# Loading three adapter chunks as two half transfers, each with its own wait

## The chip, the core and the metric

The kernel runs on one core of one Trainium2 chip. The metric is device time in microseconds for one execution, the median of several. The core's engines work side by side and meet at semaphores: TensorE (PE) multiplies, VectorE (DVE) and ScalarE (ACT) convert and add, SyncE (SP) issues nearly all transfers, GpSimd (POOL) a few late ones.

## The reference

The input x is 8 batches of 128 tokens by 512 features, float32. With `ids` and `labels` one integer per batch:

```python
y = einsum('bsi,boi->bso', x, L0_cond_weight[ids])          # an adapter of 512x512 per batch
x = x + einsum('bsi,oi->bso', y, wd * block_scale) + bias0  # wd is scaled in blocks of 128x128
c = einsum('bsi,oi->bso', x, w1) + bias1 + 0.5 * lora(x, labels)
coeffs = softmax(mean_s(c) @ Wq.T @ keys.T / sqrt(128))
x = x + c @ worg.T + sum_e coeffs[e] * (c @ down[e]) @ up[e]
```

## The kernel before

All weights pass through eight staging buffers in SBUF, `staged[0..7]`, 512 KB each (128 partitions by 1024 float32). A 512x512 weight is two such chunks, and a chunk holds two k tiles of 512 columns (`CK = 2`). The list `stream` gives the order in which SP issues chunks. The first eight are: chunks 0 and 1 of batch 0's adapter, 2 and 3 of batch 1's, 4 (first half of batch 2's adapter), 5 (first half of wd), 6 (second half of batch 2's adapter), 7 (second half of wd). Each of them has a buffer of its own, so none of them waits; chunk 8 and those after it reuse a buffer and wait until its contents have been used. In front of the first chunk of batches 1, 2, 3 and on, SP issues that batch's x (256 KB). After chunk 7 it reads the later adapter numbers from memory, and then goes on with batch 3's x and chunk 8.

Stage A multiplies x by the adapter. For batches 0 to 2 it is "direct": PE takes float32 x and float32 staged weights as they are, one logical matmul per k tile, which the profile shows as two records of 128x512 (L719). For the later batches ACT and DVE first split each number into a high and a low part, and PE makes three passes (L691 to L693). `turn_y` (L737) transposes a batch's result: ACT copies it out of PSUM (L342), PE transposes it, ACT rounds it to `y_hi` (L349), DVE subtracts to get `y_lo` (L482).

Stage F multiplies y by the scaled wd. For that DVE scales the two k tiles of chunk 5 (L497), ACT rounds each (L335), DVE forms the low parts (L482). The orders of ACT and DVE are written out by hand. DVE's order at the start is

```python
split_y(0)
scale_wd(0)
scale_wd(1)
split_wd(0)
split_wd(1)
split_y(1)
scale_wd(2)
```

and PE's is batch 0; batch 1 with `turn_y(0)` in the middle; batch 2 with `turn_y(1)` in the middle; then `stage_f0_first`, the first part of stage F, which begins with

```python
pe.wait_ge(y_lo, HB // 2)
for c in range(CHUNKS):
    pe.wait_ge(wd_lo, CK * (c + 1))
```

so it needs `split_y(0)` and `split_y(1)` from DVE, then the low parts of wd chunk by chunk. All later stages follow on PE in a fixed order.

Of the kernel before, what the change touches and what calls it, by code (L numbers as in the profile page):

```python
# [43 lines left out]
def adaln_ffn_program(nc, xT, adapter_ids, labels, w0, wd, wd_scale, bias0, w1, bias1,  # L44
                      lora_a, lora_bT, worg, down, up, keysT, wqT, out):
    B, _, KT, S = xT.shape
    N_ADAPT, _, WCOLS = w0.shape
    FEAT = WCOLS // KT
    N_LABEL, _, _, R = lora_a.shape
# [12 lines left out]
    CK = 2  # L62
    CHUNKS = KT // CK
    CCOLS = CK * FEAT
    STAGES = 8
# [13 lines left out]
    stream += chunks_of(("worg", 0), ("down", 0), ("up", 0))  # L79
    chunk_no = {key: n for n, key in enumerate(stream)}  # L80
    assert DIRECT * CHUNKS + CHUNKS == STAGES

    def is_direct(key):
        return key[0] == "w0" and key[1] < DIRECT
# [23 lines left out]
    with ExitStack() as ctx:  # L108
        def sb(name, shape, dt=F32):
            return ctx.enter_context(nc.sbuf_tensor(name, shape, dt))  # L110

        def sem(name):
            return ctx.enter_context(nc.semaphore(name))
# [5 lines left out]
        staged = [sb(f"staged{i}", [P, CCOLS]) for i in range(STAGES)]  # L119
# [54 lines left out]
        coeff_ps = misc_bank[:, 32:32 + KT * B].rearrange("p (t b) -> p t b", b=B)  # L174

        stage_in = [sem(f"stage_in{i}") for i in range(STAGES)]
        x_in = [sem(f"x_in{b}") for b in range(B)]
        lora_a_in = [sem(f"lora_a_in{b}") for b in range(B)]
        small_in = {n: sem(f"{n}_in") for n in ("scale", "bias0", "bias1", "wq", "keys")}
# [47 lines left out]
        def half_x1(h, m):  # L227
            return x1[:, HB * h:HB * (h + 1), m, :]


        @block.sync
        def _(sp):
            sources = {"wd": wd, "w1": w1, "worg": worg, "down": down, "up": up}

            def wait_consumed(key):
                if is_direct(key):
                    sp.wait_ge(a_done, CHUNKS * key[1] + key[2] + 1)
                elif key[0] == "wd":
                    sp.wait_ge(wd_lo, CK * (key[2] + 1))
                else:  # L240
                    sp.wait_ge(w_lo, splits_to[key])

            def load_x(b):
                sp.dma_start(x1[:, b, :, :], xT[b]).then_inc(x_in[b], 16)  # L244

            def load_chunk(n, adapter):
                kind, b, c = stream[n]
                src = sources[kind] if kind != "w0" else w0[bass.ds(adapter, 1)].rearrange("a p n -> (a p) n")
                sp.dma_start(staged[n % STAGES][:, :], src[:, c * CCOLS:(c + 1) * CCOLS])\  # L249
                  .then_inc(stage_in[n % STAGES], 16)  # L250

            def read_adapters(b0, b1):

                return nc.values_load_multi_w_load_instructions(  # L254
                    adapter_ids[0:1, b0:b1], engines=[mybir.EngineType.SP],
                    skip_runtime_bounds_check_because="each is checked by s_assert_within ahead of its first use")[1]

            adapters = list(read_adapters(0, EARLY))
            for n in range(len(stream)):
                kind, b, c = stream[n]  # L260
                if kind == "w0" and c == 0:
                    adapter = nc.s_assert_within(adapters[b], 0, N_ADAPT - 1)  # L262
                    if b >= 1:
                        load_x(b)
                if n >= STAGES:
                    wait_consumed(stream[n - STAGES])
                load_chunk(n, adapter if kind == "w0" else None)
                if n == STAGES - 1:
                    adapters += read_adapters(EARLY, B)
            for h in range(HALVES):  # L270
                for n, (m, _, b0, b1) in enumerate(out_tiles[h], tiles_before[h]):
                    sp.wait_ge(out_ready, n + 1)
                    sp.dma_start(out[h, m, :, b0:b1, :], half_x1(h, m)[:, b0:b1, :]).then_inc(out_stored[n], 16)
            for stored in out_stored:
                sp.wait_ge(stored, 16)
# [27 lines left out]
        def _(act):  # L303
# [10 lines left out]

            def split_weight(kind, b, c):
                n = chunk_no[kind, b, c]
                act.wait_ge(stage_in[n % STAGES], 16 * (n // STAGES + 1))
                src = staged[n % STAGES][:, :].rearrange("p (k n) -> p k n", k=CK)
                if kind == "w0":
                    j = CHUNKS * b + c  # L320
                    if j >= CHUNKS * DIRECT + W0_SLOTS:
                        act.wait_ge(a_done, j - W0_SLOTS + 1)
                    nc.scalar.activation(w0_pair[j % W0_SLOTS][0][:, :, :], src, ACT.Copy).then_inc(w_hi, 1)
                    return
                if kind == "up":
                    act.wait_ge(group_done, group_no["F", 1, KT - 1] + 1)
                if kind in ("down", "worg"):
                    act.wait_ge(a_done, CHUNKS * B)
                hi = resident[kind][0]
                nc.scalar.activation(hi[:, c * CK:(c + 1) * CK, :], src, ACT.Copy).then_inc(w_hi, 1)  # L330
# [91 lines left out]
            split_wd(3)  # L422
            split_x(3)
            split_weight("w0", 3, 0)
            split_weight("w0", 3, 1)
            split_y(2)
            split_x(4)
            split_weight("w0", 4, 0)
            split_weight("w0", 4, 1)
            copy_y(3)  # L430
# [49 lines left out]
        def _(dve):  # L480
# [8 lines left out]
            def scale_wd(k):  # L489

                n = chunk_no["wd", 0, k // CK]
                if k == 0:
                    dve.wait_ge(small_in["scale"], 16)
                if k % CK == 0:
                    dve.wait_ge(stage_in[n % STAGES], 16 * (n // STAGES + 1))
                blocks = staged[n % STAGES][:, k % CK * FEAT:(k % CK + 1) * FEAT].rearrange("p (m n) -> p m n", m=KT)
                nc.vector.tensor_tensor(blocks, blocks, scale_sb[:, :, k:k + 1].to_broadcast([P, KT, P]), ALU.mult)\  # L497
                    .then_inc(wd_scaled, 1)
# [115 lines left out]
            nc.vector.memset(zeros[:, :], 0.0).then_inc(zeros_ready, 1)  # L614
# [7 lines that stand above are left out]
            scale_wd(3)  # L622
            split_wd(2)
# [63 lines left out]
        def _(pe):  # L687
            def three_passes(acc, stationary, moving, first=False, last=False):

                (s_hi, s_lo), (m_hi, m_lo) = stationary, moving  # L690
                nc.tensor.matmul(acc, s_hi, m_hi, start=first, stop=False)  # L691
                nc.tensor.matmul(acc, s_hi, m_lo, start=False, stop=False)  # L692
                return nc.tensor.matmul(acc, s_lo, m_hi, start=False, stop=last)  # L693
# [7 lines left out]
            def acts_tile(two, k):  # L701
                return parts(two, slice(None), k, slice(None))

            def stage_a(b, c, meanwhile=None):

                n, j = chunk_no["w0", b, c], CHUNKS * b + c
                direct = is_direct(stream[n])
                if c == 0 and b >= 2:
                    pe.wait_ge(y_copied, b - 1)
                if direct:  # L710
                    pe.wait_ge(x_in[b], 16)
                    pe.wait_ge(stage_in[n % STAGES], 16 * (n // STAGES + 1))
                else:
                    pe.wait_ge(x_lo, b - DIRECT + 1)
                    pe.wait_ge(w_lo, splits_to["w0", b, c])
                for kk in range(CK):
                    k = c * CK + kk
                    if direct:
                        last = nc.tensor.matmul(y_bank[b % 2][:, :], x1[:, b, k, :],  # L719
                                                staged[n % STAGES][:, kk * FEAT:(kk + 1) * FEAT],  # L720
                                                start=k == 0, stop=k == KT - 1)
                    else:
                        last = three_passes(y_bank[b % 2][:, :], acts_tile(x_pair[b % 2], k),
                                            acts_tile(w0_pair[j % W0_SLOTS], kk), k == 0, k == KT - 1)
                    if meanwhile and kk == CK - 1:
                        meanwhile()
                last.then_inc(a_done, 1)
# [151 lines left out]
            def stage_a_and_turn(b):  # L879
                stage_a(b, 0, lambda: turn_y(b - 1))  # L880
                stage_a(b, 1)
# [78 lines left out]
```

## Time and profile before

| what | us |
|---|---|
| median of three runs | 159.67 |
| lowest and highest run | 159.40 and 159.76 |
| the profiled execution, its own time | 159.25 |
| its span, from the first to the last instruction | 157.6 |

The profile is of one execution, so its rows are set against its own time, 159.25 us, of which 1.65 us lie outside the span. PE is busy for 151.4 us of the span, DVE for 77.0, ACT for 58.3. All times in rows count from the start of the span.

### The profile page before, as it was taken

What the parts mean: (1) busy time and instruction counts of PE and PEld (TensorE: products, weight loads), DVE (VectorE), ACT (ScalarE), POOL (GpSimd) and SP (SyncE); (2) the same over time, 40 slices, a digit from 0 to 9 for tenths busy, and PEclk for the clock granted to TensorE, in tenths of its full rate; (3) what the DMA queues carried; (4) which work ended last, traced back from release to release, by engine and by line L of the source; (5) the groups of instructions that cost most, each with busy time, mean ns of one, the idle gap of its engine ahead of it and who ended that gap; (6) DMA issues with size and microseconds to landing.
All of it is one profiled execution on the core that took longest, in us unless ns stands there. A gap on an engine that the chain in (4) does not pass through costs nothing.

```text
span 157.6 us, 2104 instructions
## 1 busy us (share of the span) xinstructions
PE 151.4 (96%) x780; PEld 125.9 (80%) x780; DVE 77.0 (49%) x137; ACT 58.3 (37%) x111; POOL 8.5 (5%) x24
## 2 busy tenths in 40 slices
PE   6689999999999999999999999999999999999992
PEld 6535499889898888998889788778888888889892
DVE  0001799589997975756850364427344413000221
ACT  3002598496879526422901612036443200000000
POOL 2000002162240000000000000000000000000000
PEclk9999999999999999999999999999999999999999
DMA  2899999999977000000000000000000042200224
GB/s 70 271 330 421 408 403 405 397 399 308 402 221 244 0 0 0 4 0 0 0 0 0 4 0 0 0 0 0 4 0 0 0 125 75 67 4 0 67 67 133
DMA packets 10074, 19.03 MB, mean 121 GB/s; under 512 B 1360, under 2 KB 5456, under 8 KB 10064
## 3 DMA queue, kind: packets, MB, share of 16 engines
q1 hardware_dynamic: 8992, 17.57, 31.1%
q0 software_dynamic: 496, 1.05, 2.2%
q10 hardware_dynamic: 576, 0.27, 0.6%
q8 instruction: 6, 0.10, 0.3%
q14 instruction: 4, 0.03, 0.1%
HBM read 16.79 MB, written 2.10 MB: 120 GB/s over the span
## 4 chain that ended last, share of the span: by engine, by line
PE 91%; DMA 4%; SPq 2%; issue 1%; DVE 0%
PE bank L691 27%; PE bank L692 26%; PE bank L693 26%; PE bank L719 5%; DMA staged<-w 4%; PE bank L807 2%; PE bank L737 2%; PE bank L823 1%; SPq L254 1%; SPq L249 1%; PE bank L862 1%; PE bank L875 0%; DVE x L611 0%; SPq L262 0%; SPq L244 0%
## 5 line engine op out<-in xcount | busy, mean ns | idle before, releaser
L611 DVE TENSOR_TENSOR x<-bank,x 128x512 f32<-128x512 f32 (+1 forms) x9 | 5.7, 632 | 25.4 <-PE bank L693 25.4
L691 PE MATMUL bank<-y_hi,wd_hi 128*128 128x256 f32 (+1 forms) x60 | 17.8, 297 | 0.0
L692 PE MATMUL bank<-y_lo,wd_hi 128*128 128x256 f32 (+1 forms) x60 | 17.4, 290 | 0.0
L693 PE MATMUL bank<-y_hi,wd_lo 128*128 128x256 f32 (+1 forms) x60 | 17.4, 289 | 0.0
L719 PE MATMUL bank<-staged,x 128*128 128x512 f32 x24 | 11.1, 598 | 2.1 <-DMA staged<-w 2.1
L482 DVE TENSOR_TENSOR y_lo<-bank,y_hi 128x512 fp32r<-128x512 f32 x8 | 5.5, 684 | 14.5 <-ACT y_hi L349 14.5
L692 PE MATMUL bank<-x1s_lo,w_hi 128*128 128x512 f32 x32 | 12.5, 390 | 0.0
L691 PE MATMUL bank<-x1s_hi,w_hi 128*128 128x512 f32 x32 | 12.5, 390 | 0.0
L691 PEld LDWEIGHTS bank<-y_hi,wd_hi 128*128 128x128 f32 x60 | 11.4, 190 | 1.3 <-DVE y_lo L482 1.1
L693 PE MATMUL bank<-x1s_hi,w_lo 128*128 128x512 f32 x32 | 12.5, 389 | 0.0
L693 PEld LDWEIGHTS bank<-y_hi,wd_lo 128*128 128x128 f32 x60 | 11.4, 191 | 0.2
L692 PEld LDWEIGHTS bank<-y_lo,wd_hi 128*128 128x128 f32 x60 | 11.4, 191 | 0.2
L482 DVE TENSOR_TENSOR worg_lo<-staged,worg_hi 128x1024 fp32r<-128x1024 f32 x8 | 9.7, 1223 | 2.2 <-ACT worg_hi L330 1.3
L719 PEld LDWEIGHTS bank<-staged,x 128*128 128x128 f32 x24 | 4.2, 190 | 7.0 <-issue 7.0
L342 ACT ACTIVATE y_tok<-bank 128x512 f32<-128x512 f32 x8 | 4.8, 597 | 13.2 <-PE bank L719 9.6
L357 ACT ACTIVATE x1s_hi<-x 128x512 fp32r<-128x512 f32 x8 | 5.0, 630 | 9.8 <-DVE x L528 8.4
L602 DVE SCALAR_TENSOR_TENSOR c_lo<-bank,coeffs,c_hi 128x128 fp32r<-128x128 f32 x16 | 4.5, 344 | 6.4 <-ACT c_hi L410 6.4
L482 DVE TENSOR_TENSOR down_lo<-staged,down_hi 128x1024 fp32r<-128x1024 f32 x6 | 7.1, 1218 | 0.3 <-ACT down_hi L330 0.3
L693 PEld LDWEIGHTS bank<-x1s_hi,w_lo 128*128 128x128 f32 x32 | 6.0, 188 | 1.3
L692 PEld LDWEIGHTS bank<-x1s_lo,w_hi 128*128 128x128 f32 x32 | 6.0, 188 | 1.2
L692 PE MATMUL bank<-c_lo,wd_hi 128*128 128x512 f32 (+1 forms) x20 | 6.9, 347 | 0.0
L691 PE MATMUL bank<-c_hi,wd_hi 128*128 128x512 f32 (+1 forms) x20 | 6.9, 347 | 0.0
(116 smaller groups left out, 351.0 us busy)
## 6 DMA issues: line engine op xcount, KB each, us to landing
staged<-w SPq DMA_DIRECT2D x18, 512.0 KB, 9.1
x<-xT SPq DMA_DIRECT2D x7, 256.0 KB, 7.8
out<-x SPq DMA_DIRECT2D x7, 256.0 KB, 2.6
staged<-wd SPq DMA_DIRECT2D x2, 512.0 KB, 9.6
staged<-worg SPq DMA_DIRECT2D x2, 512.0 KB, 8.1
staged<-down SPq DMA_DIRECT2D x2, 512.0 KB, 7.8
staged<-up SPq DMA_DIRECT2D x2, 512.0 KB, 4.2
lora_a_sb<-lora_a POOLq DMA_DIRECT2D x8, 64.0 KB, 5.2
```

What stands on the lines that cost most here:

```text
L249: sp.dma_start(staged[n % STAGES][:, :], src[:, c * CCOLS:(c + 1) * CCOLS])\
L342: nc.scalar.activation(y_tok[b % 2][:, :], y_bank[b % 2][:, :], ACT.Copy).then_inc(y_copied, 1)
L357: nc.scalar.activation(by_batch(x1_pair[0][:, m, :]), half_x1(h, m), ACT.Copy).then_inc(f_hi, 1)
L482: return nc.vector.tensor_tensor(out_lo, value, f32(hi), ALU.subtract)
L602: last = nc.vector.scalar_tensor_tensor(h_of[h][1][:, t, cols], bank[group_bank[g]][:, cols], coeffs[:, t, HB * h + b:HB * h + b + 1], f32 ...
L611: nc.vector.tensor_tensor(x1_tile, by_batch(bank[at][:, :])[:, b0:b1, :], x1_tile, ALU.add)\
L691: nc.tensor.matmul(acc, s_hi, m_hi, start=first, stop=False)
L692: nc.tensor.matmul(acc, s_hi, m_lo, start=False, stop=False)
L693: return nc.tensor.matmul(acc, s_lo, m_hi, start=False, stop=last)
L719: last = nc.tensor.matmul(y_bank[b % 2][:, :], x1[:, b, k, :], staged[n % STAGES][:, kk * FEAT:(kk + 1) * FEAT], start=k == 0, stop=k == K ...
L737: last = nc.tensor.transpose(t_bank[:, k * P:(k + 1) * P], y_tok[b % 2][:, k * P:(k + 1) * P], ident[:, :])
L807: last = nc.tensor.matmul(misc_bank[:, cols], a_tile, part[:, k, cols], start=k == 0 and part is x1_pair[0], stop=k == KT - 1 and part is ...
```

## The change

Chunks 0, 2 and 6 (the first chunk of batch 0's adapter, the first of batch 1's, the second of batch 2's) are each issued as two transfers of 256 KB, one per k tile, each with a semaphore of its own. Stage A no longer waits for the whole of such a chunk, but for each half ahead of its k tile. The waits for later contents of the same buffers count one transfer less. Transfers of the other chunks stay as they were.

```diff
+    IN_HALVES = [chunk_no["w0", 0, 0], chunk_no["w0", 1, 0], chunk_no["w0", 2, 1]]
+
+    def loads_through(n):
+
+        return sum(q % STAGES == n % STAGES and q not in IN_HALVES for q in range(n + 1))
...
+        half_in = {n: [sem(f"half_in{n}_{kk}") for kk in range(CK)] for n in IN_HALVES}
...
             def load_chunk(n, adapter):
...
+                if n in IN_HALVES:
+                    for kk, arrived in enumerate(half_in[n]):
+                        at = c * CCOLS + kk * FEAT
+                        sp.dma_start(staged[n % STAGES][:, kk * FEAT:(kk + 1) * FEAT], src[:, at:at + FEAT])\
+                          .then_inc(arrived, 16)
+                    return
                 sp.dma_start(staged[n % STAGES][:, :], src[:, c * CCOLS:(c + 1) * CCOLS])\
                   .then_inc(stage_in[n % STAGES], 16)
...
-                act.wait_ge(stage_in[n % STAGES], 16 * (n // STAGES + 1))
+                act.wait_ge(stage_in[n % STAGES], 16 * loads_through(n))
...
-                    dve.wait_ge(stage_in[n % STAGES], 16 * (n // STAGES + 1))
+                    dve.wait_ge(stage_in[n % STAGES], 16 * loads_through(n))
...
-                    pe.wait_ge(stage_in[n % STAGES], 16 * (n // STAGES + 1))
+                    if n not in IN_HALVES:
+                        pe.wait_ge(stage_in[n % STAGES], 16 * loads_through(n))
...
                 for kk in range(CK):
                     k = c * CK + kk
+                    if n in IN_HALVES:
+                        pe.wait_ge(half_in[n][kk], 16)
```

## Rows read from the trace of the kernel before

**Rows 1.** The page: its head, and the chain that ended last by engine.
```profile
span 157.6 us, 2104 instructions
...
PE 91%; DMA 4%; SPq 2%; issue 1%; DVE 0%
```

**Rows 2.** The chain that ended last, in order of time, 0 to 26 us: start, us, what.
```profile
4.93 6.97 DMA staged<-w
```

**Rows 3.** Timeline of PE: start, us, instruction [idle before it and its releaser].
```profile
7.74 3.67 PE L719 MATMUL bank<-staged,x 128*128 128x512 f32 x8 [1.47 <-DMA staged<-w]
12.03 1.95 PE L719 MATMUL bank<-staged,x 128*128 128x512 f32 x4 [0.63 <-DMA staged<-w]
...
18.14 1.88 PE L719 MATMUL bank<-staged,x 128*128 128x512 f32 x4
19.87 0.39 PE L691 MATMUL bank<-y_hi,wd_hi 128*128 128x256 f32 x1
```

**Rows 4.** Timeline of DVE, 15 to 21 us.
```profile
16.53 1.29 DVE L497 TENSOR_TENSOR staged<-staged,scale_sb 128x512 f32<-128x512 f32 x2 [0.74 <-DMA staged<-wd]
17.92 1.29 DVE L482 TENSOR_TENSOR wd_lo<-staged,wd_hi 128x512 fp32r<-128x512 f32 x2
19.13 0.68 DVE L482 TENSOR_TENSOR y_lo<-bank,y_hi 128x512 fp32r<-128x512 f32 x1
19.73 1.28 DVE L497 TENSOR_TENSOR staged<-staged,scale_sb 128x512 f32<-128x512 f32 x2
```

**Rows 5.** Timeline of SP's queue: the issues of batch 1's x to batch 3's x.
```profile
4.40 0.34 SPq L244 DMA_DIRECT2D x<-xT  x1
...
4.93 0.34 SPq L249 DMA_DIRECT2D staged<-w  x1
...
5.45 0.34 SPq L249 DMA_DIRECT2D staged<-w  x1
...
6.09 0.95 SPq L244 DMA_DIRECT2D x<-xT  x1
7.23 0.34 SPq L249 DMA_DIRECT2D staged<-w  x1
7.61 0.46 SPq L249 DMA_DIRECT2D staged<-wd  x1
8.25 0.33 SPq L249 DMA_DIRECT2D staged<-w  x1
8.63 0.43 SPq L249 DMA_DIRECT2D staged<-wd  x1
13.88 0.34 SPq L244 DMA_DIRECT2D x<-xT  x1
```

**Rows 6.** DMA issues, the first eight of rows 5 in order: KB, us to landing.
```profile
x<-xT SPq DMA_DIRECT2D x1, 256.0 KB, 5.3
...
staged<-w SPq DMA_DIRECT2D x1, 512.0 KB, 7.0
...
staged<-w SPq DMA_DIRECT2D x1, 512.0 KB, 7.7
...
x<-xT SPq DMA_DIRECT2D x1, 256.0 KB, 7.8
...
staged<-w SPq DMA_DIRECT2D x1, 512.0 KB, 7.9
...
staged<-wd SPq DMA_DIRECT2D x1, 512.0 KB, 8.8
...
staged<-w SPq DMA_DIRECT2D x1, 512.0 KB, 9.4
...
staged<-wd SPq DMA_DIRECT2D x1, 512.0 KB, 10.4
```

**Rows 7.** Windows: stretch, busy us of each engine (instructions), granted clock, DMA share, GB/s.
```profile
8.00:10.50 2.50, 2.50 (x7) 1.06 (x7) 0.00 (x0) 0.00 (x0) 0.00 (x0) 1.00 0.99 295
...
13.00:16.50 3.50, 3.50 (x13) 1.78 (x12) 0.69 (x1) 0.92 (x2) 0.00 (x0) 1.00 1.01 415
```

## The prediction

> **What bounds the kernel now.** I read the page first. PE carries 91% of the chain that ended last and the DMA 4% [rows 1], so a loading change can only act at the few places where PE waits for data. The chain in order of time shows one such piece: the transfer of chunk 2, issued at 4.93, holds the chain for 6.97 us, to 11.90 [rows 2]. PE's timeline shows the same from the other side: 1.47 us idle before chunk 0 is used at 7.74, and 0.63 us idle before chunk 2 is used at 12.03 [rows 3]. These are the only two waits of PE for a transfer, and the second is the one on the chain. From 12.03 on the chain is PE's own work.
>
> The reader should not stop there, because a chain names only the wait that ended last, not the one that ended just before it. So I read what else must be there when the first part of stage F starts at 19.87 [rows 3]. PE finishes batch 2 with four records from 18.14; (19.87 - 18.14) / 4 = 0.43 us each, so PE's own work fills the time exactly up to 19.87. But DVE's `split_y(1)`, which stage F needs, starts at 19.13 and takes 0.68: it ends at 19.81 [rows 4], 0.06 us ahead. Two paths arrive together. The second one does not come from PE: DVE follows its fixed order, scale, scale, low part, low part, `split_y(1)`, and from 16.53 it goes through these five with practically no gap. What it idled for before 16.53, 0.74 us, is the landing of wd's first chunk, chunk 5 [rows 4]. So stage F starts at the landing of chunk 5 plus about 3.4 us, whatever PE does before.
>
> The landings come from the issue times and the times to landing [rows 5, 6]: batch 1's x 4.40 + 5.3 = 9.70; chunk 2 4.93 + 7.0 = 11.93; chunk 3 5.45 + 7.7 = 13.15; batch 2's x 6.09 + 7.8 = 13.89; chunk 4 7.23 + 7.9 = 15.13; chunk 5 7.61 + 8.8 = 16.41; chunk 6 8.25 + 9.4 = 17.65; chunk 7 8.63 + 10.4 = 19.03. They come one after the other at a full stream: from 13.0 to 16.5 the DMA share is 1.01 at 415 GB/s [rows 7].
>
> **The change part by part.**
>
> *The split waits.* The last four chunks in that list come (19.03 - 13.89) / 4 = 1.285 us apart, and a transfer of 256 KB takes 13.89 - 13.15 = 0.74. So of a halved chunk the first half should land about 0.75 us ahead of the second. Chunk 2's first half then lands at 11.93 + 0.2 - 0.75 = 11.4 (the 0.2 is worked out below), and PE starts batch 1 there instead of at 12.03. Its k tile takes 2 x 0.43 = 0.86, to 12.24, when the second half is there (12.13). PE is through chunk 2 at 13.10 instead of 12.03 + 4 x 0.43 = 13.75, a lead of 0.65. Chunk 3 (now 13.35) is there after the turn of batch 0's result, and chunk 4 (15.33) costs about 0.1 of the lead at most. Chunk 6 in halves saves PE nothing in before's schedule, as it landed at 17.65, ahead of 18.14; it only keeps the lead from being lost, since the whole chunk would land after the time at which PE now comes to it, about 17.5. So PE is done with batch 2 about 0.6 us earlier, at 19.2 to 19.3. The halves of chunk 0 bring PE's start forward too, but that runs into the wait for chunk 2 and is worth nothing by itself.
>
> *Where the lead goes.* At 19.2 PE meets the wait for `split_y(1)`. None of DVE's five instructions moves with PE: they hang on chunk 5, and their order is fixed. ACT's pieces between them, which round the two scaled tiles, follow DVE. PE's lead therefore becomes idle time before stage F. That is the step on which the forecast rests: the lead of 0.6 us is worth nothing, and only chunk 5's landing counts.
>
> *What the split costs chunk 5.* Two of the three halved chunks stand ahead of it. From the rows, two transfers of 256 KB take 2 x 0.74 = 1.48 against 1.285 for one of 512 KB, 0.2 more; that is the upper end, as landings are given to 0.1 us. The lower end is nothing, since the bytes are the same and the stream is full. A gain is excluded, as the split removes no byte ahead of chunk 5. I take the middle, 0.1 each, as the two ends are near each other: 2 x 0.1 = 0.2 us.
>
> A harsher bound from above exists. Chunk 2 landed 11.93 - 9.70 = 2.23 after the x ahead of it, 0.95 more than the 1.285 of a later chunk, and the rate from 8.0 to 10.5 was 295 GB/s at a DMA share of 0.99 [rows 7]. The engines were as busy as later and moved less. I can't tell from before what this slow stretch hangs on. If it comes with each transfer that touches a new adapter, both halves pay it: 0.95 for chunk 2 and as much for chunk 0, 1.9 us. I lean to the low end, because chunk 3, the other half of the same adapter's columns, follows at 1.22 and shows none of it.
>
> *SP's queue.* Three more issues, 5.45 - 4.93 = 0.52 us each [rows 5], delay what is behind them: chunk 5 by two, from 7.61 to 8.65, batch 3's x and chunk 8 by three, from 13.88 to 15.4. Chunk 5's bytes can't move before those of chunk 4, which land at 15.13, and the stream has work to 19.03 when batch 3's x is queued. So the full stream hides all 1.56 us. If that cover went, the next to be late would be batch 3's stage A, which on PE stands behind the first part of stage F.
>
> *The rest.* The added waits of PE for second halves fall into time in which it waits for data or holds the lead, and the changed counts of ACT and DVE replace waits one for one. These cost nothing while the lead lasts; without it they are single queue instructions.
>
> *Behind stage F's start.* Chunk 7 moves with all three splits, 0.3, to 19.33; DVE scales it at 19.73 + 0.2, so it is still early. All later transfers shift by 0.3 with a stage that shifts by 0.2, and PE has no later wait for a transfer.
>
> **Sum.** Gain of the lead 0, chunk 5 later 2 x 0.1 = 0.2, rest 0: 159.25 + 0.2 = 159.45 for the profiled execution. That one is 0.42 below the median of the runs, 159.67; on the median the forecast is 159.87. A measurement of this kernel can tell about 0.2%, 0.32 us, from no change, so this reads as the same time.
>
> **Rivals.**
>
> *A: the lead is kept.* PE's 0.65 would count if chunk 5 landed that much earlier, or in executions where DVE's path has slack. The time would be 159.67 - 0.65 = 159.0. For it: the chain of the profile names chunk 2's transfer. Against it: the 0.06 us between 19.81 and 19.87, and both paths hang on the same stream, 16.41 - 11.93 = 4.48 us apart at its full rate, so a slower or faster start moves both. It decides only if chunk 5 comes 0.3 us earlier. The Trainium skill, "Perfetto Trace Analysis", section "DMA Optimizations", says splitting may let some transfers start sooner and so the whole finish sooner, if the DMA engines are generally idle. The shares of 0.99 and 1.01 [rows 7] say that they are not idle here.
>
> *B: the smaller transfers slow the stream.* The slow stretch is paid by each half, chunk 5 lands up to 1.9 us later and so does stage F: 159.67 + 1.9 = 161.6, or 160.6 if only one chunk pays. It decides from 0.3 us on chunk 5's landing. For it: chunk 2's 0.95. Against it: chunk 3. The same section of the Trainium skill's "Perfetto Trace Analysis" says that larger transfers use the bandwidth better, and advises joining rows of 2 KB into 4 or 8 KB; this change goes the other way. The 0.74 of a 256 KB transfer against half of 1.285 says that it costs little in the full stream; in the slow stretch no row shows it.
>
> *C: the halves do not come sooner.* The engines work on both at once and both land together. Then PE starts as before, and the time is again 159.67 + 0.2, now with PE and DVE both late.
>
> **How the numbers follow.** Forecast 0.60, C 0.05, both within 0.2%; A 0.15, faster; B 0.20, slower. So faster 0.15, same 0.65, slower 0.20. The likeliest time is 159.87. Its own range is 159.4 to 160.2: half of the runs' spread (0.18) below no cost, and 0.4 plus the same above. The range for 8 in 10 goes on to 159.2 on A's side and to 160.7 on B's, where one chunk pays the slow stretch; that leaves out most of A, 0.1, and half of B, 0.1.
>
> **What would show it.** In the profile after: batch 1's first matmul at about 11.4 instead of 12.03; PE idle for some 0.7 us before stage F, released by DVE's `y_lo`; DVE's scale of chunk 5 at about 16.7; stage F's first matmul about 0.2 after 19.87. I am wrong if stage F starts ahead of 19.5 (chunk 5 came earlier, or DVE's path was not the limit), or after 20.3 (the stream lost more than the splits' 0.2).

## The result, and the profile after

| | runs | median, us | lowest and highest |
|---|---|---|---|
| before | 22 | 159.12 | 158.55 and 162.25 |
| after | 22 | 159.93 | 159.25 and 161.29 |

The ratio is 1.0061, with a 95% interval from 1.0042 to 1.0079: the change makes the kernel slower by about 0.8 us. Here and below, medians are of all runs, while ratios leave out runs over 1.5% above the fastest of their kernel, so the two need not agree to the last digit. The time is near the forecast of 159.87, but only because the kernel before came out at 159.12 in this larger set of runs instead of 159.67. The likeliest case, no change that can be measured, did not come; a mild form of rival B did.

The profiled executions hide this. Both took 159.25 us; that is the lowest of the 22 runs after, and above the median of the 22 before. The profile after is therefore read for the order of events, not for the loss. Its page, with the chain by engine:

```profile
span 157.6 us, 2113 instructions
...
PE 86%; DMA 5%; SPq 4%; DVE 2%; issue 1%; ACT 0%; DVEq 0%
```

DVE has 2% of the chain now, against 0% before [rows 1]. The chain in order of time, 0 to 26 us, shows what it did (start, us, what):

```profile
8.06 8.29 DMA staged<-wd
16.45 0.70 DVE staged L510
17.18 0.64 ACT wd_hi L348
17.84 1.29 DVE wd_lo L495 x2
19.14 0.61 DVE y_lo L495
19.79 0.39 PE bank L704
```

The transfer that holds the chain is no longer chunk 2 [rows 2], it is chunk 5, the first of wd. After it comes DVE's row of five with ACT's piece inside it, then stage F. PE's timeline answers to [rows 3] (lines moved by 13 to 16, L735 is the old L719):

```profile
6.91 2.04 PE L735 MATMUL bank<-staged,x 128*128 128x512 f32 x4 [1.21 <-DMA staged<-w]
...
11.30 1.95 PE L735 MATMUL bank<-staged,x 128*128 128x512 f32 x4 [0.15 <-DMA staged<-w]
...
17.41 1.88 PE L735 MATMUL bank<-staged,x 128*128 128x512 f32 x4
19.79 0.39 PE L704 MATMUL bank<-y_hi,wd_hi 128*128 128x256 f32 x1 [0.50 <-DVE y_lo L495]
```

Batch 1 starts at 11.30 instead of 12.03, and PE comes to its last four records of batch 2 at 17.41 instead of 18.14: the lead of 0.73 is there. It ends as 0.50 us of idle time ahead of stage F, released by DVE.

### The profile page after: what moved, and what is told of

Its sections match the earlier page's. It is cut to its first block, busy times and chain, and to the rows that moved or that the text cites. A ratio compares the mean times of both kernels' runs of the same rounds, so it can differ in the third digit from the quotient of the medians.

```text
span 157.6 us, 2113 instructions
## 1 busy us (share of the span) xinstructions
PE 151.4 (96%) x780; PEld 125.2 (79%) x780; DVE 77.1 (49%) x137; ACT 58.7 (37%) x111; POOL 8.6 (5%) x24
## 4 chain that ended last, share of the span: by engine, by line
PE 86%; DMA 5%; SPq 4%; DVE 2%; issue 1%; ACT 0%; DVEq 0%
PE bank L704 27%; PE bank L705 26%; PE bank L706 26%; DMA staged<-wd 5%; PE bank L823 2%; PE bank L753 2%; PE bank L839 1%; SPq L259 1%; SPq L267 1%; DVE wd_lo L495 1%; SPq L262 1%; PE bank L878 1%; DVE staged L510 0%; SPq L251 0%; ACT wd_hi L348 0%
## 5 line engine op out<-in xcount | busy, mean ns | idle before, releaser
L735 PE MATMUL bank<-staged,x 128*128 128x512 f32 x24 | 11.4, 606 | 1.6 <-DMA staged<-w 1.6
L735 PEld LDWEIGHTS bank<-staged,x 128*128 128x128 f32 x24 | 4.0, 189 | 7.0 <-issue 5.8
```

## The experiments

Twelve kernels ran in three groups; each group shared its runs of the kernel before. All ratios are against that kernel.

**First group: which split costs?** Each was made from the change.

Chunks 0 and 2 in halves:

```diff
-    IN_HALVES = [chunk_no["w0", 0, 0], chunk_no["w0", 1, 0], chunk_no["w0", 2, 1]]
+    IN_HALVES = [0, 2]
```

> Chunks 0 and 2 in halves, chunk 6 whole. Measured so far: the change makes the kernel 0.6% slower, about 0.8 us by the medians, where 0.2 was forecast. Slow-stretch theory: the loss is paid where an adapter's memory is touched first, by chunks 0 and 2, so it stays whole here: 1.004 to 1.006. Uniform theory (each split ahead of chunk 5 costs the same 0.4 us): the same 1.004 to 1.006. Queue theory (each further issue of SP costs, wherever it stands): two thirds, 1.003 to 1.004. Lead theory (PE arriving early at stage F does harm by itself): without halves of chunk 6 PE comes only a little before the wait, so 1.000 to 1.002.

Measured: 159.91 us median, ratio 1.0063 (1.0027 to 1.0099). The loss stays without chunk 6's split; the lead theory is out. The interval leaves the other three theories open.

Chunks 1 and 3 in halves (`IN_HALVES = [1, 3]`):

> Chunks 1 and 3 in halves instead of 0, 2 and 6: the second chunks of the same two adapters, also ahead of chunk 5. Slow-stretch theory: only the 0.1 us per split of a full stream, 1.000 to 1.002. Uniform theory: as much as halves of 0 and 2, 1.004 to 1.006. Queue theory: 1.003 to 1.004.

Measured: 159.76, ratio 1.0048 (1.0003 to 1.0093). The interval covers all three theories.

Chunk 6 in halves (`IN_HALVES = [6]`):

> Chunk 6 alone in halves. It stands behind chunk 5, so by the forecast's reading (stage F starts at chunk 5's landing plus 3.4 us) and by the slow-stretch and uniform theories nothing is lost: 0.999 to 1.001. Queue theory: a third of the loss, about 1.002.

Measured: 161.50 (158.71 to 166.82), ratio 0.9980 (0.9915 to 1.0045). The runs scattered so widely that the ratio rests on five of the twelve; it is undecided. In its profile stage F starts at 19.73 and the execution takes 159.14, as before's would.

The three halved chunks with whole waits:

```diff
-                    if n not in IN_HALVES:
-                        pe.wait_ge(stage_in[n % STAGES], 16 * loads_through(n))
+                    if n in IN_HALVES:
+                        for arrived in half_in[n]:
+                            pe.wait_ge(arrived, 16)
+                    else:
+                        pe.wait_ge(stage_in[n % STAGES], 16 * loads_through(n))
...
-                    if n in IN_HALVES:
-                        pe.wait_ge(half_in[n][kk], 16)
```

> The three chunks in halves as in the change, but PE waits for both halves ahead of the first k tile, so it gets no lead. Slow-stretch and uniform theories: the transfers alone make the loss and the lead is worth nothing, so the time is that of the change, 1.004 to 1.007. If the lead is worth something after all, this is slower than the change, up to 1.010. Lead theory: the loss goes away, 1.000 to 1.002.

Measured: 160.43, ratio 1.0047 (1.0000 to 1.0093). As slow as the change, so the loss needs no lead; the lower end of the interval just touches no change.

The group was too scattered, and a profile told why. In that of chunks 1 and 3 in halves, PE's timeline has all twelve records of batch 0 and batch 1's first half in one row, 0.59 us each instead of 0.43:

```profile
7.64 7.08 PE L735 MATMUL bank<-staged,x 128*128 128x512 f32 x12 [2.18 <-DMA staged<-w]
```

The windows of the same profile, us by us, give the granted clock in the third column from the end:

```profile
7.00:8.00 1.00, 0.36 (x1) 0.30 (x2) 0.00 (x0) 0.00 (x0) 0.00 (x0) 0.93 0.98 307
8.00:9.00 1.00, 1.00 (x2) 0.34 (x1) 0.00 (x0) 0.00 (x0) 0.00 (x0) 0.50 0.98 340
9.00:10.00 1.00, 1.00 (x2) 0.34 (x1) 0.00 (x0) 0.00 (x0) 0.00 (x0) 0.50 1.06 346
10.00:11.00 1.00, 1.00 (x3) 0.37 (x2) 0.00 (x0) 0.00 (x0) 0.00 (x0) 0.50 0.88 297
```

PE had idled 2.18 us, and worked at half clock (1.2 instead of 2.4 GHz) for three us. Some executions lose the clock and some do not: the mean granted clock over the span was below 0.995 in 15 of the 35 runs of the kernel before here, and in 3 to 6 of 12 of each experiment. Among the runs that the ratios use and that kept the clock, the medians are 158.68 for the kernel before, 159.87 for chunks 0 and 2, 159.59 for chunks 1 and 3, 159.89 for whole waits and 159.55 for chunk 6. The last two rest on five runs each, so whether chunk 6's split costs something was open here.

**Second group: the same with the clock kept.** Sixteen warm-up matmuls instead of eleven keep PE busy until chunk 0 lands:

```diff
-    WARM_UP = 11
+    WARM_UP = 16
```

> The kernel before with 16 warm-up matmuls instead of 11, so that PE is busy until chunk 0 lands. In the runs so far some executions show a granted clock of 0.50 between 8 and 11.5 us, after PE had idled for about 2 us. Clock theory: those executions go away, the time is that of the executions with a full clock, 158.6 to 159.6, and the ratio to before 0.992 to 0.998. If the longer warm-up only delays PE: 1.000 to 1.004.

> The change with 16 warm-up matmuls. With the clock out of the comparison, what is left against the kernel before with 16 is the transfers alone. Transfer theory (slow-stretch or uniform): slower than that one by 0.6 to 1.0 us, so 0.998 to 1.003 against the kernel before. Clock theory (the loss is all due to the clock): as fast as the kernel before with 16.

> Chunks 0 and 2 in halves, 16 warm-up matmuls. Slow-stretch and uniform theories: as the change with 16 warm-up matmuls, 0.6 to 1.0 us slower than the kernel before with 16.

> Chunks 1 and 3 in halves, 16 warm-up matmuls. Slow-stretch theory: at most 0.2 us slower than the kernel before with 16 warm-up matmuls. Uniform theory: 0.6 to 1.0 us slower than it, as chunks 0 and 2 in halves.

Measured, all with 16 warm-up matmuls; none of these 47 runs lost the clock, against 15 of 34 of the kernel before beside them:

| kernel | median, us | lowest to highest | ratio to before (95%) | against its own "before with 16" |
|---|---|---|---|---|
| before | 158.58 | 158.25 to 160.26 | 0.9975 (0.9936 to 1.0013) | |
| the change | 159.86 | 159.72 to 160.56 | 1.0069 (1.0043 to 1.0094) | +1.28 |
| halves of 0 and 2 | 160.02 | 159.89 to 162.01 | 1.0075 (1.0034 to 1.0115) | +1.44 |
| halves of 1 and 3 | 159.17 | 158.38 to 160.62 | 1.0004 (0.9965 to 1.0044) | +0.59 |

The change costs 1.28 us, more than the 0.6 to 1.0 expected, and neither theory hits the last row: by the medians, halves of the second chunks cost under half of that, but not nothing (its chunk 5 lands at 8.07 + 8.2 = 16.27, against 15.81 below). The queue theory goes too, as two further issues cost 1.44 with chunks 0 and 2 and 0.59 with chunks 1 and 3. Chunk 6's split shows no cost: with it the loss is 1.28, without it 1.44. The profiles of this group lie near their medians (158.66, 159.86, 159.99, 159.20), so they can be laid side by side. Shown of each are DVE's scale of chunk 5 and the first matmul of stage F. The kernel before with 16, DVE's and then PE's timeline:

```profile
15.91 1.29 DVE L497 TENSOR_TENSOR staged<-staged,scale_sb 128x512 f32<-128x512 f32 x2 [0.69 <-DMA staged<-wd]
```

```profile
7.46 3.67 PE L719 MATMUL bank<-staged,x 128*128 128x512 f32 x8 [0.62 <-DMA staged<-w]
...
19.25 0.39 PE L691 MATMUL bank<-y_hi,wd_hi 128*128 128x256 f32 x1
```

The change with 16:

```profile
17.11 1.29 DVE L510 TENSOR_TENSOR staged<-staged,scale_sb 128x512 f32<-128x512 f32 x2 [1.65 <-DMA staged<-wd]
```

```profile
20.45 0.39 PE L704 MATMUL bank<-y_hi,wd_hi 128*128 128x256 f32 x1 [0.47 <-DVE y_lo L495]
```

Halves of 0 and 2, and then of 1 and 3, DVE's and PE's timeline of each:

```profile
17.24 1.29 DVE L510 TENSOR_TENSOR staged<-staged,scale_sb 128x512 f32<-128x512 f32 x2 [1.65 <-DMA staged<-wd]
...
20.58 0.39 PE L704 MATMUL bank<-y_hi,wd_hi 128*128 128x256 f32 x1
```

```profile
16.41 1.29 DVE L510 TENSOR_TENSOR staged<-staged,scale_sb 128x512 f32<-128x512 f32 x2 [0.76 <-DMA staged<-wd]
...
19.75 0.39 PE L704 MATMUL bank<-y_hi,wd_hi 128*128 128x256 f32 x1
```

Stage F starts at 19.25, 20.45, 20.58 and 19.75: each time 3.34 us after that scale. The execution takes 139.4 us beyond stage F's start in all four (158.66 - 19.25 = 139.41, 159.86 - 20.45 = 139.41, 159.99 - 20.58 = 139.41, 159.20 - 19.75 = 139.45). The whole difference is when chunk 5 lands. Its issue and its time to landing, first in the kernel before with 16 (7.01 + 8.8 = 15.81), then in the change with 16 (8.37 + 8.6 = 16.97):

```profile
7.01 0.44 SPq L249 DMA_DIRECT2D staged<-wd  x1
...
staged<-wd SPq DMA_DIRECT2D x1, 512.0 KB, 8.8
```

```profile
8.37 0.63 SPq L262 DMA_DIRECT2D staged<-wd  x1
...
staged<-wd SPq DMA_DIRECT2D x1, 512.0 KB, 8.6
```

Where chunk 5 loses the time is read from issue and landing. In the kernel before with 16, batch 1's x lands at 4.38 + 4.8 = 9.18 and chunk 2 at 4.91 + 6.4 = 11.31:

```profile
4.38 0.34 SPq L244 DMA_DIRECT2D x<-xT  x1
...
4.91 0.34 SPq L249 DMA_DIRECT2D staged<-w  x1
```

```profile
x<-xT SPq DMA_DIRECT2D x1, 256.0 KB, 4.8
...
staged<-w SPq DMA_DIRECT2D x1, 512.0 KB, 6.4
```

In the change with 16 that x lands at 4.89 + 5.4 = 10.29 and chunk 2's second half at 5.93 + 6.6 = 12.53:

```profile
4.89 0.34 SPq L251 DMA_DIRECT2D x<-xT  x1
...
5.93 0.50 SPq L259 DMA_DIRECT2D staged<-w  x1
```

```profile
x<-xT SPq DMA_DIRECT2D x1, 256.0 KB, 5.4
...
staged<-w SPq DMA_DIRECT2D x1, 256.0 KB, 6.6
```

Here 1.11 is lost by batch 1's x, behind chunk 0's halves, and 0.11 more by chunk 2. With halves of 0 and 2 it is the other way round: x at 4.89 + 4.5 = 9.39 (0.21 lost), chunk 2's second half at 5.94 + 6.7 = 12.64 (1.12 more):

```profile
x<-xT SPq DMA_DIRECT2D x1, 256.0 KB, 4.5
...
staged<-w SPq DMA_DIRECT2D x1, 256.0 KB, 6.7
```

So in these two profiles one of the two split chunks pays about 1.1 us, in one the first, in the other the second. What lies behind moves at the full rate. The windows of these two profiles, first the kernel before with 16 and then halves of 0 and 2, each cover from the landing of batch 1's x to that of chunk 2, and 4.5 us after:

```profile
9.20:11.30 2.10, 1.93 (x5) 0.57 (x3) 0.00 (x0) 0.13 (x1) 0.00 (x0) 1.00 0.96 316
11.30:15.80 4.50, 4.33 (x13) 2.21 (x14) 0.69 (x1) 1.25 (x3) 0.00 (x0) 1.00 1.03 417
```

```profile
9.40:12.60 3.20, 2.56 (x7) 0.76 (x5) 0.00 (x0) 0.60 (x1) 0.00 (x0) 1.00 0.86 283
12.60:17.10 4.50, 4.50 (x14) 2.13 (x14) 0.69 (x1) 1.19 (x2) 0.00 (x0) 1.00 1.03 419
```

The slow stretch of [rows 7] lasts 3.2 us at 283 GB/s instead of 2.1 at 316; after it both run at 417 to 419 GB/s.

**Third group: what the slow stretch is.** All with 16 warm-up matmuls. Batch 1 multiplied by batch 0's adapter, in the kernel before; its own adapter is left out, so batch 1's result is not that of the reference:

```diff
-                    adapter = nc.s_assert_within(adapters[b], 0, N_ADAPT - 1)
+                    adapter = nc.s_assert_within(adapters[0 if b == 1 else b], 0, N_ADAPT - 1)
```

> The kernel before with 16 warm-up matmuls, and batch 1 multiplied by batch 0's adapter instead of its own, so that chunks 2 and 3 read the memory that chunks 0 and 1 have just read. With 16 warm-up matmuls alone, chunk 2 landed 2.1 us after batch 1's x, where a chunk in the full stream takes 1.28. First-touch theory (the slow stretch is the first reading of an adapter's memory): chunk 2 lands about 1.3 us after batch 1's x, chunk 5 about 0.8 us earlier, stage F starts 0.3 us earlier, where PE then binds, and the time is 158.3 against 158.6. Start-up theory (the slow stretch belongs to the time after the start, whatever is read): chunk 2 lands 2.1 us after batch 1's x again, 158.6.

Measured: 159.23 median (158.22 to 165.38), ratio 0.9958 (0.9912 to 1.0004). By the time it is undecided; these runs scattered widely, and in the profiled one SP's first issue came 1.1 us late. The landings say more: batch 1's x at 5.27 + 5.2 = 10.47, chunk 2 at 5.74 + 6.0 = 11.74, only 1.27 apart, as in the full stream.

```profile
5.27 0.37 SPq L244 DMA_DIRECT2D x<-xT  x1
...
5.74 0.42 SPq L249 DMA_DIRECT2D staged<-w  x1
```

```profile
x<-xT SPq DMA_DIRECT2D x1, 256.0 KB, 5.2
...
staged<-w SPq DMA_DIRECT2D x1, 512.0 KB, 6.0
```

From 10.5 to 11.7 the stream moved 416 GB/s. So chunk 2 paid no slow stretch when its memory had just been read, as the first-touch theory says. But this does not decide against the start-up theory, because batch 1's x landed 1.29 us later here (10.47 against 9.18), and chunk 2 moved after 10.5. In the kernel before with 16, whose chunk 2 reads its own adapter, the stream is at its full rate from 10.5 on as well:

```profile
9.20:10.50 1.30, 1.30 (x4) 0.57 (x3) 0.00 (x0) 0.00 (x0) 0.00 (x0) 1.00 0.91 255
10.50:11.30 0.80, 0.63 (x2) 0.00 (x0) 0.00 (x0) 0.13 (x1) 0.00 (x0) 1.00 1.02 415
```

Two other landings speak against first touch as a sufficient cause. Chunk 5 is the first reading of wd, and in the kernel before with 16 it lands 1.28 after chunk 4 (15.81 - (6.63 + 7.9)), at the full stream's pace. And in the last kernel of this group chunk 2 reads its own adapter for the first time, and lands 1.5 after the transfer ahead of it instead of 2.1.

The same in the change:

> The change with 16 warm-up matmuls, and batch 1 multiplied by batch 0's adapter. First-touch theory, the halves pay there: the split of chunk 2 costs only 0.1, that of chunk 0 what it costs there; chunk 5's landing and the time lie between the change with 16 warm-up matmuls (159.86) and the kernel before with 16 (158.58), about 159.0. Start-up theory: 159.9 as without it.

Measured: 159.45 median, ratio 0.9994 (0.9951 to 1.0037). Chunk 2's second half landed 1.85 us after batch 1's x, less than the 2.24 with its own adapter, but more than a whole chunk's 1.27 above. So the halves cost something though the memory was read before. By the time, the run lies between the two theories' 159.0 and 159.9.

Chunks 0 and 2 as two transfers of 64 partitions each, PE waiting for both:

```diff
-                        at = c * CCOLS + kk * FEAT
-                        sp.dma_start(staged[n % STAGES][:, kk * FEAT:(kk + 1) * FEAT], src[:, at:at + FEAT])\
+                        rows = slice(kk * P // CK, (kk + 1) * P // CK)
+                        sp.dma_start(staged[n % STAGES][rows, :], src[rows, c * CCOLS:(c + 1) * CCOLS])\
```

> Chunks 0 and 2 as two transfers of 256 KB each, but cut by partitions: 64 rows of 4 KB each instead of 128 rows of 2 KB; PE waits for both; 16 warm-up matmuls. Row-size theory (rows of 2 KB make the slow stretch longer): the loss goes away, about 158.7. Transfer theory (a further transfer costs, whatever its rows): as chunks 0 and 2 in halves by columns, 160.0.

Measured: 161.45 median of six, ratio 1.0117 (1.0049 to 1.0186), the highest ratio of all. PE's timeline, batch 0 and the first half of batch 1:

```profile
8.36 1.95 PE L736 MATMUL bank<-staged,x 128*128 128x512 f32 x4 [0.70 <-DMA staged<-w]
10.55 1.96 PE L736 MATMUL bank<-staged,x 128*128 128x512 f32 x4 [0.23 <-DMA staged<-w]
14.52 1.96 PE L736 MATMUL bank<-staged,x 128*128 128x512 f32 x4 [2.02 <-DMA staged<-w]
```

Neither theory hits this, as both gave 160.0 at most. Rows of 4 KB do not save the time, but the cut by partitions has a cost of its own that spreads to whole transfers: batch 1's x lands 1.37 after chunk 1 (5.38 + 6.4 against 4.61 + 5.8), where it took 0.6 in the kernel before with 16. So whether rows of 2 KB make the column halves dear is not shown. The Trainium skill, "DMA: Bandwidth & Descriptors", section "Rules for kernel authors", advises one transfer over all 128 partitions in place of two over halves of them; this run agrees, with its ratio of 1.0117 against the 0.9975 of the kernel before with 16 in the second group.

Batch 1's x issued early, no chunk split:

```diff
+            act.dma_start(x1[:, 1, :, :], xT[1]).then_inc(x_in[1], 16)
             act.dma_start(scale_sb[:, :, :], wd_scale.partition_broadcast(P)).then_inc(small_in["scale"], 16)
...
-                    if b >= 1:
+                    if b >= 2:
                         load_x(b)
```

> The kernel before with 16 warm-up matmuls, and batch 1's x issued by ACT right behind batch 0's x, in a time in which the DMA stands nearly still (29 GB/s from 3 to 4 us), instead of by SP between chunks 1 and 2. No chunk is split. If stage F's start hangs on chunk 5 and on PE, all landings from chunk 2 on come up to 0.65 us earlier, PE's wait for chunk 2 of 0.34 us goes away and PE binds: 158.2 to 158.3, the fastest so far. If x and chunk 0 get into each other's way: 158.6 or more.

Measured: 159.40 median (158.27 to 164.55), ratio 0.9993 (0.9946 to 1.0039); no gain that can be told. In its profile, 159.04, chunk 2 lands at 4.54 + 5.8 = 10.34, only 1.5 after chunk 1 (3.73 + 5.1 = 8.83):

```profile
4.54 0.34 SPq L249 DMA_DIRECT2D staged<-w  x1
...
staged<-w SPq DMA_DIRECT2D x1, 512.0 KB, 5.8
```

Stage F does start early, at 18.87, but the rest takes 140.17 instead of 139.4. ACT's timeline shows a new wait:

```profile
18.87 0.42 PE L692 MATMUL bank<-y_hi,wd_hi 128*128 128x256 f32 x1
```

```profile
40.52 0.72 ACT L366 ACTIVATE lora_a_parts<-lora_a_sb 128x256 fp32r<-128x256 f32 x2 [1.13 <-DMA lora_a_sb<-lora_a]
```

POOL issued its last transfer of that group at 35.31, against 32.08 in the kernel before with 16, and ACT had to wait for it. The gain was given back 22 us later. That the early x caused this is not shown: in the profile of the change with batch 0's adapter, where x was not moved, POOL issued the same transfer at 35.98, ACT waited longer still, and the rest took 159.67 - 19.43 = 140.24.

```profile
41.16 0.73 ACT L378 ACTIVATE lora_a_parts<-lora_a_sb 128x256 fp32r<-128x256 f32 x2 [1.27 <-DMA lora_a_sb<-lora_a]
```

An estimate without that wait is 18.87 + 139.4 = 158.27; the fastest of the twelve runs took 158.27 too.

## Why the prediction was right and wrong

*The number.* That the measured 159.93 lies 0.06 from the forecast is luck. The time before from which the sum started was 0.55 too high (159.67 against 159.12), and the loss was 0.61 too small (0.2 against 0.81).

*What sets stage F.* Right wherever PE is ready in time. Stage F follows DVE's scale of chunk 5 by 3.34 us before (19.87 - 16.53), after (19.79 - 16.45) and in all four profiles of the second group, and the time is stage F's start plus 139.4 in these six. "Whatever PE does before" was too strong: where PE ran at half clock, or chunk 5 came early, PE came last. Stage F then started 4.02 after that scale with chunks 1 and 3 in halves (11 warm-up matmuls), 3.73 with whole waits and 3.96 with x early.

*The lead is worth nothing.* Right. PE's lead was 0.73 in the profile after (0.65 forecast) and became 0.50 us of idle time released by `y_lo`. With whole waits, and so no lead, the kernel was no slower than the change to within its interval.

*What the split costs chunk 5.* This is the step that failed, as a term that was mis-sized: 2 x 0.1 = 0.2, taken from the full stream. With the clock kept it is 16.97 - 15.81 = 1.16 (chunk 5 at 8.37 + 8.6 in the change with 16, at 7.01 + 8.8 in the kernel before with 16). The prediction called itself wrong if stage F started after 20.3; the profile after does not show that, with 19.79, but with the clock kept it starts at 20.45. The working had the bound that applied, 0.95 for a chunk that pays the slow stretch again, and set it aside because chunk 3 lands 1.22 after chunk 2. But chunk 3 moves behind the slow stretch, where the stream has its full rate, so its 1.22 says nothing of a transfer within that stretch. I should have priced the halves of chunks 0 and 2 by chunk 2's own 2.23. Rival B, to which the prediction gave a chance of 0.20, had the better price: for one chunk 160.6 - 159.67 = 0.9, against the 0.8 of the result and the 1.16 here.

*SP's queue, the waits, the rest.* These did hold where they were tested: batch 3's x was issued at 13.28 after, even earlier than 13.88, and PE idled for no later transfer of weights.

*Rival A* did not come. *Rival C* did not either: chunk 2's halves landed 5.42 + 5.8 = 11.22 and 5.93 + 5.9 = 11.83 in the profile after.

*What no step spoke of:* the clock. Part of the scatter, and of the kernel before's higher runs, are executions at half clock around 8 to 11 us. Of the runs of the kernel before beside the second group, those that the comparison uses have a median of 158.64 with a full clock and 159.87 without. It may have hidden part of the cost in the result: of the 22 runs before, eleven lie at 158.55 to 158.93 and eleven from 159.32 up, so their median falls between two groups of times, while none of the 22 runs after lost the clock. That is not shown, as the clock of the 22 before is not recorded; 1.28, measured with the clock kept, is the better figure for the cost.

What stays open is what the slow stretch is, and why a further transfer makes it longer. Neither first touch nor rows of 2 KB was settled as the cause, and no run split chunk 0 or chunk 2 alone.

## What to carry to other kernels

Before making a load arrive earlier for one engine, look for the second path that reaches the same gate; a few hundredths of a microsecond between two arrivals mean that speeding up one of them alone is worth no more than that. Price a split by the stretch of the stream in which the split transfer moves, not by the full stream behind it. Here the cheaper step was to leave the transfers whole and to keep PE warm until the first chunk lands: the kernel before with 16 warm-up matmuls had the lowest median, 158.58 us, though its ratio of 0.9975 (0.9936 to 1.0013) does not quite tell it from the kernel before.

## What the runs showed of the hardware that was not expected

- Chunk 2, 512 KB in one transfer, landed 2.1 us behind the transfer ahead of it in the kernel before with 16, 1.27 when the same memory had been read shortly before and the loads were issued 1.1 us late, and 1.5 when it was read for the first time but x no longer stood ahead of it. What decides this is open.
- Two transfers of 256 KB instead of one of 512 KB cost up to 1.1 us in that stretch; the stream behind it ran at 417 to 419 GB/s with and without the split.
- After PE had idled 2.18 us the granted clock was 0.50 from 8 to 11 us; after 1.47 us [rows 3] it stayed at full.
